# The shared expert's chunks of batches 0 and 1 go first in a fused attention and mixture-of-experts kernel

## The chip, the core and the metric

The program runs on one core of one Trainium2 chip. The metric is the device time of one execution in microseconds (us), lower is better. The engines of the core are called as in the profile: PE (matrix products), ACT (activations and copies), DVE (vector work), POOL (GpSimd vector work) and SP (which only issues DMAs here).

## The reference

The input is `x` with 4 batches of 512 tokens of width 128. A modulated layer norm, attention over the whole batch and a gated residual come first, then a second modulated layer norm and a mixture of experts, with a second gated residual. All is in 32-bit floats. The second half, cut to what matters:

```
h = _layernorm(x) * (1 + cb) + sb
router_probs = softmax(h @ router_w + router_b)              # 8 experts
topk_probs, topk_idx = top_k(router_probs, 2)
weights = zeros_like(router_probs).at[tokens, topk_idx].add(topk_probs)
shared_out = gelu(h @ sw1 + sb1) @ sw2 + sb2                 # one shared expert, hidden width 256
h1 = gelu(einsum('td,edh->teh', h, rw1) + rb1)               # eight routed experts, hidden width 256
expert_out = einsum('teh,ehd->ted', h1, rw2) + rb2
x = x + gb * (shared_out + einsum('ted,te->td', expert_out, weights))
```

Every routed expert is computed for every token, and its hidden activations are scaled by the token's routing weight, which is zero for six of the eight.

## The kernel before, in words

Each engine has a stream of its own, written by hand in program order, and the streams meet only at semaphores; nothing is scheduled by a compiler, so an instruction that waits holds everything behind it on its engine. A semaphore counts completions: `accumulated` at 20 means that twenty second products are done.

The mixture of experts works in *chunks*. A chunk (b, k) is batch b and one half (128 columns) of an expert's hidden layer; k = 0 and 1 are the shared expert, k = 2 to 17 the eight routed ones, so that there are 4 x 18 = 72 chunks. Their place in the order is called position K, 0 to 71. Before, K runs through batch 0, then 1, 2 and 3. A chunk passes through five steps:

- `hidden(K)` on PE: the first product. Every full product is three matmuls (high by high, low by high, high by low part of a split float), at L910, L911 and L912, which show `h_hi,w_hi` and the like for `hidden`.
- `gelus(K)` on ACT (L536, writes `p_sb`, as act_sb is called in the trace).
- `weigh(K)` on DVE, for routed chunks only (L846, writes `pt_sb`): the product with the token's weight for this expert, which has to lie in every partition, in `wb_even` for batches 0 and 2 and in `w_sb` for 1 and 3.
- `split_hi(K)` on ACT (L548, `t_hi`) and `split_lo(K)` on DVE (L854, `t_lo`).
- `accumulate(K)` on PE: the second product, into one of two banks by batch (L910 to L912 with `t_hi` and `t_lo`).

PE issues `hidden(K + 4)` and then `accumulate(K)`. ACT issues `gelus(K + 1)` and then `split_hi(K)`. DVE issues `weigh(K + 1)` and then `split_lo(K)`, with other small work between them. When a batch's last chunk is accumulated, `y_evac` on ACT (L561) reads its bank; it stands on ACT behind `split_hi` of chunk (b + 1, 2).

The routing weights of a batch are made in four stretches. `router(b)` on PE (L999) and `router_logits` on DVE (L659 to L664) give the logits, at positions set by `LOGITS_LATE`. POOL takes the exponential (`ex`, L379; ACT for batch 0). DVE does 18 small `router_steps` (L675), one to three of them beside each chunk from `ROUTE_AT` on, which end in the tile `wst`. Then `w_transposes` on PE (L1010), `weight_rows` on ACT (L554, `wt_rows`), one DMA to `wt_dram` and eight broadcast DMAs back on SP (L302 and L311) bring them to `wb_even` or `w_sb`. `WT_AT` says beside which k of a batch the transposes for the next one stand.

The normalised input of the experts is made late for three of the batches: `norm2` on POOL (L350, L361, L365: a reciprocal root and two passes), `n2_transposes` on PE (L987), `h2_make` on ACT (L482 and L484, `h` and `h_hi`), and `h2_split_lo` on POOL (L383, `h_lo`). `residual` on DVE (L644) ends the attention: PE's `project_out` (L975) for one half batch waits for the residual of the half before it.

Of the kernel before, what the change touches and what calls it, by code (L numbers as in the profile page):

```python
# [15 lines left out]
def adaln_attention_moe(nc, x, early, late, router_b, w1, w2, rb2, out):  # L16
# [34 lines left out]
    ROUTE_STEPS = 18  # L51
    ROUTE_AT = (6, 0)
    WT_AT = (13, 12)

    with ExitStack() as ctx:
# [208 lines left out]
        out_ready = sem("out_ready")  # L264

        block = ctx.enter_context(nc.Block())

# [8 lines left out]
        def weighed(K):  # L276

            b, k = divmod(K, NK)
            return b * (NK - HC) + max(0, k + 1 - HC)

# [54 lines left out]
        def _(pool):  # L335
# [61 lines left out]
            for u in range(U):  # L397
# [14 lines left out]
                if u >= 3:  # L412
                    for e in range(NE * (u - 3) // (U - 3), NE * (u - 2) // (U - 3)):
                        weights_lo(e)
            add_vrow(B - 1)
            norm2(B - 2)
            router_exp(1)
            norm2(B - 1)
            h2_split_lo(1)
            for b in range(2, B):  # L420
# [5 lines left out]
        def _(act):  # L426
# [100 lines left out]
            def gelus(K):  # L527
                b, k = divmod(K, NK)
                act.wait_ge(hidden_ready, K + 1)
                if K >= SL:  # L530
                    if (K - SL) % NK < HC:
                        act.wait_ge(t_hi_ready, K - SL + 1)
                        act.wait_ge(t_lo_ready, K - SL + 1)
                    else:
                        act.wait_ge(weighed_ready, weighed(K - SL))
                act.activation(act_sb[:, K % SL], hid_ps[K % AHEAD][:], ACT.Gelu, bias=b1[:, k // HC, k % HC:k % HC + 1]).then_inc(gelu_ready, 1)  # L536

            def split_hi(K):
                k = K % NK
                if k < HC:  # L540
# [27 lines left out]
            for K in range(B * NK):  # L568
                b, k = divmod(K, NK)
                if 2 <= K + 1 < B * NK:  # L570
# [4 lines left out]
                split_hi(K)  # L575
                if K == 0:
                    weight_rows(0)
# [9 lines left out]
        def _(dve):  # L587
# [67 lines left out]
            def router_logits(b):  # L655
                dve.wait_ge(router_mm, b + 1)
                if b == 0:
                    dve.wait_ge(small_in, 64)
                dve.tensor_tensor(lg[:, b], (o_ps if b else q_ps)[:, 0:T * E].rearrange("p (t e) -> p t e", t=T),  # L659
                                  rb_sb[:, None, :].to_broadcast([P, T, E]), ALU.add).then_inc(logits_ready, 1)  # L660
# [56 lines left out]
            def weights_t(b):  # L717
                dve.wait_ge(wt_rows_ready, b + 1)
                if b >= 2:
                    dve.wait_ge(accumulated, (b - 1) * NK)  # L720
                dve.tensor_copy(wt_t[:, b % 2], a_ps[0:KW, :]).then_inc(wt_t_ready, 1)
# [112 lines left out]
            def weigh(K):  # L834
                b, k = divmod(K, NK)
                if k < HC:
# [4 lines left out]
                if K >= SL:  # L841
                    dve.wait_ge(t_hi_ready, K - SL + 1)
                    dve.wait_ge(t_lo_ready, K - SL + 1)
                elif K == HC:
                    dve.wait_ge(context_ready, U)
                dve.tensor_tensor(t_sb[:, K % SL], act_sb[:, K % SL], wb[b % 2][:, e - 1], ALU.mult).then_inc(weighed_ready, 1)  # L846

            def split_lo(K):
                k = K % NK
                dve.wait_ge(t_hi_ready, K + 1)  # L850
# [21 lines left out]
            for K in range(B * NK):  # L872
                b, k = divmod(K, NK)
                if K == HC - 1:
# [4 lines left out]
                if K + 1 < B * NK:  # L879
                    weigh(K + 1)  # L880
                if b + 1 < B:
                    if k == ROUTE_AT[b > 0]:
                        route = router_steps(b + 1)
                    if k >= ROUTE_AT[b > 0]:
                        next(route, None)
# [7 lines left out]
                if b + 1 < B:  # L893
                    if k >= ROUTE_AT[b > 0] and (b == 0 or k < 5):
                        next(route, None)
# [11 lines left out]
        def _(pe):  # L907
# [151 lines left out]
            def hidden(K):  # L1059
                b, k = divmod(K, NK)  # L1060
                e, c = divmod(k, HC)
# [14 lines left out]
            def accumulate(K):  # L1076
                b, k = divmod(K, NK)
# [44 lines left out]
            hidden(2)  # L1122
            w_transposes(0)
            project_out(U - 1)
            hidden(3)
            for K in range(B * NK):
                b, k = divmod(K, NK)
                n = K + AHEAD
# [46 lines left out]
```

## Time and profile before

| | us |
|---|---|
| two runs | 184.22 and 184.54, median 184.38 |
| the profiled execution, its own time | 183.23 |
| its span, first to last instruction | 181.2 |
| PE busy | 162.3 (90%) |
| DVE busy | 149.6 (83%) |
| ACT busy | 135.4 (75%) |
| POOL busy | 67.1 (37%) |

The profiled execution's own time is 2.03 us longer than its span and 1.15 us shorter than the median of the two runs. The busy shares are means over the whole span; the granted clock of PE over the span was 0.991 of its full 2.4 GHz.

### The profile page before, as it was taken

What the parts mean: (1) busy time and instruction counts of PE and PEld (TensorE: products, weight loads), DVE (VectorE), ACT (ScalarE), POOL (GpSimd) and SP (SyncE); (2) the same over time, 40 slices, a digit from 0 to 9 for tenths busy, and PEclk for the clock granted to TensorE, in tenths of its full rate; (3) what the DMA queues carried; (4) which work ended last, traced back from release to release, by engine and by line L of the source; (5) the groups of instructions that cost most, each with busy time, mean ns of one, the idle gap of its engine ahead of it and who ended that gap; (6) DMA issues with size and microseconds to landing.
All of it is one profiled execution on the core that took longest, in us unless ns stands there. A gap on an engine that the chain in (4) does not pass through costs nothing.

```text
span 181.2 us, 2936 instructions
## 1 busy us (share of the span) xinstructions
PE 162.3 (90%) x781; PEld 132.5 (73%) x781; DVE 149.6 (83%) x385; ACT 135.4 (75%) x254; POOL 67.1 (37%) x69
## 2 busy tenths in 40 slices
PE   0699999999999495967799999999999999999992
PEld 0687888889886464845588887888888887888860
DVE  2898765796699769599999899989999978889971
ACT  2138998979689227737869998888978889978852
POOL 3247595669896408999629000000000000000000
PEclk9999999999999997999999999999999999999999
DMA  5970000000000047000001921008501019400001
GB/s 187 382 323 0 4 0 2 0 0 4 0 2 0 1 176 278 17 0 0 2 0 57 329 86 58 0 4 258 208 4 58 0 24 284 163 31 27 2 0 58
DMA packets 6751, 13.71 MB, mean 76 GB/s; under 512 B 920, under 2 KB 1328, under 8 KB 6480
## 3 DMA queue, kind: packets, MB, share of 16 engines
q1 hardware_dynamic: 6736, 13.54, 21.6%
q8 instruction: 6, 0.10, 0.2%
q14 instruction: 9, 0.07, 0.1%
HBM read 12.42 MB, written 1.11 MB: 75 GB/s over the span
## 4 chain that ended last, share of the span: by engine, by line
PE 51%; DVE 4%; ACT 4%; issue 3%; DMA 3%; DVEq 0%; ACTq 0%
PE bank L910 16%; PE bank L912 16%; PE bank L911 16%; DVE t_lo L854 2%; DMA wb_even<-wt_dram 2%; DVE pt_sb L846 2%; ACT t_hi L548 1%; PE bank L1010 1%; ACT h L482 1%; DMA wt_dram<-wt_rows 1%; ACT p_sb L536 1%; PE bank L1104 1%; PE bank L987 1%; PE bank L1114 0%; PE bank L999 0%
## 5 line engine op out<-in xcount | busy, mean ns | idle before, releaser
L536 ACT ACTIVATE p_sb<-bank,late_sb 128x512 f32<-128x512 f32 x72 | 49.3, 685 | 6.6 <-PE bank L912 5.8
L548 ACT ACTIVATE t_hi<-pt_sb 128x512 fp32r<-128x512 f32 x64 | 40.1, 627 | 12.7 <-DVE pt_sb L846 12.3
L854 DVE TENSOR_TENSOR t_lo<-pt_sb,t_hi 128x512 fp32r<-128x512 f32 x64 | 46.5, 726 | 2.5 <-ACT t_hi L548 2.1
L910 PE MATMUL bank<-t_hi,w_hi 128*128 128x512 f32 x72 | 29.8, 415 | 5.9 <-DVE t_lo L854 3.4
L910 PE MATMUL bank<-h_hi,w_hi 128*128 128x512 f32 x72 | 29.5, 410 | 0.0
L912 PE MATMUL bank<-h_hi,w_lo 128*128 128x512 f32 x72 | 28.7, 399 | 0.0
L911 PE MATMUL bank<-t_lo,w_hi 128*128 128x512 f32 x72 | 28.7, 399 | 0.0
L911 PE MATMUL bank<-h_lo,w_hi 128*128 128x512 f32 x72 | 28.7, 398 | 0.0
L912 PE MATMUL bank<-t_hi,w_lo 128*128 128x512 f32 x72 | 28.6, 398 | 0.0
L846 DVE TENSOR_TENSOR pt_sb<-p_sb,wb_even 128x512 f32<-128x512 f32 x32 | 22.7, 710 | 2.9 <-ACT p_sb L536 1.6
L846 DVE TENSOR_TENSOR pt_sb<-p_sb,w_sb 128x512 f32<-128x512 f32 x32 | 22.0, 687 | 2.8 <-ACT p_sb L536 1.3
L379 POOL TENSOR_TENSOR ex<-euler,le 128x32 f32<-128x32 f32 x3 | 17.6, 5857 | 12.0 <-DVE le L664 11.9
L910 PEld LDWEIGHTS bank<-t_hi,w_hi 128*128 128x128 f32 x72 | 13.6, 189 | 10.9 <-ACT t_hi L548 6.2
L630 DVE TENSOR_REDUCE nmax<-bank 128x1 f32<-128x512 f32 x16 | 10.9, 685 | 9.7 <-PE bank L912 9.5
L912 PEld LDWEIGHTS bank<-h_hi,w_lo 128*128 128x128 f32 x72 | 13.7, 190 | 3.3
L912 PEld LDWEIGHTS bank<-t_hi,w_lo 128*128 128x128 f32 x72 | 13.7, 190 | 3.3
L910 PEld LDWEIGHTS bank<-h_hi,w_hi 128*128 128x128 f32 x72 | 13.7, 190 | 3.0
L911 PEld LDWEIGHTS bank<-h_lo,w_hi 128*128 128x128 f32 x72 | 13.7, 190 | 3.0
L911 PEld LDWEIGHTS bank<-t_lo,w_hi 128*128 128x128 f32 x72 | 13.7, 190 | 2.6
L964 PE MATMUL bank<-pt_sb,n_sb 128*128 128x256 f32 x64 | 15.1, 379 | 0.0
L458 ACT ACTIVATE p_sb<-bank,nmax 128x512 f32<-128x512 f32 x16 | 11.0, 688 | 2.1 <-DVE nmax L630 2.0
L350 POOL TENSOR_TENSOR rstd<-ve,half 128x4 f32<-128x4 f32 x8 | 8.1, 1017 | 11.8 <-DVE ve L599 11.6
(128 smaller groups left out, 280.9 us busy)
## 6 DMA issues: line engine op xcount, KB each, us to landing
wb_even<-wt_dram SPq DMA_DIRECT2D x16, 256.0 KB, 5.1
w_sb<-wt_dram SPq DMA_DIRECT2D x16, 256.0 KB, 4.9
w_sb<-w SPq DMA_DIRECT2D x2, 1152.0 KB, 8.5
x_sb<-x SPq DMA_DIRECT2D x4, 256.0 KB, 4.8
out<-x_sb SPq DMA_DIRECT2D x3, 256.0 KB, 2.0
early_sb<-early SPq DMA_DIRECT2D x1, 386.0 KB, 3.3
out<-x_sb SPq DMA_DIRECT2D x2, 128.0 KB, 1.7
late_sb<-late SPq DMA_DIRECT2D x1, 205.5 KB, 3.8
```

Source lines behind the costliest of these rows:

```text
L350: pool.tensor_tensor(rstd[:, n, b], ve[:, n, b], half[:], ALU.pow).then_inc(rss, 1)
L379: pool.tensor_tensor(ex[:, b], euler[:], le[:, b], ALU.pow).then_inc(router_exp_ready, 1)
L458: act.activation(p_sb[:, t], s_ps[n % 2][:], ACT.Exp, bias=nmax[:, b, t:t + 1], accum_out=rsum[:, b, t:t + 1]).then_inc(probs_ready, 1)
L536: act.activation(act_sb[:, K % SL], hid_ps[K % AHEAD][:], ACT.Gelu, bias=b1[:, k // HC, k % HC:k % HC + 1]).then_inc(gelu_ready, 1)
L548: act.activation(t_hi[:, K % SL], src[:, K % SL], ACT.Copy).then_inc(t_hi_ready, 1)
L630: dve.tensor_reduce(nmax[:, n // T, n % T:n % T + 1], s_ps[n % 2][:], AX.X, ALU.max, negate=True).then_inc(row_max_ready, 1)
L846: dve.tensor_tensor(t_sb[:, K % SL], act_sb[:, K % SL], wb[b % 2][:, e - 1], ALU.mult).then_inc(weighed_ready, 1)
L854: dve.tensor_tensor(t_lo[:, K % SL], src[:, K % SL], full(t_hi[:, K % SL]), ALU.subtract).then_inc(t_lo_ready, 1)
L910: pe.matmul(ps, lhs[0], rhs[0], start=start, stop=False)
L911: pe.matmul(ps, lhs[0], rhs[1], start=False, stop=False)
L912: return pe.matmul(ps, lhs[1], rhs[0], start=False, stop=stop)
L964: i = pe.matmul(c_ps[:, 0:HT * P], n_sb[:, b, k], pt_sb[:, u % 2, k], start=(k == 0), stop=(k == T - 1))
```

## The change

The chunks get a list `SEQ` that gives (b, k) for each position K. Positions 0 to 3 are now the shared chunks of batch 0 and of batch 1; positions 4 to 19 are batch 0's routed chunks, 20 to 35 batch 1's, and from 36 on the order is the old one. Every wait that was counted from 18 chunks per batch is counted from the list. With that:

- POOL's `h2_split_lo(1)` stands ahead of `norm2(2)`, where it stood behind `norm2(3)`.
- PE's `w_transposes(0)` stands behind `accumulate(0)`, where it stood ahead of the last `project_out`, and ACT's `weight_rows(0)` goes one chunk further back.
- The router's logits of all batches go to one bank, at columns of their own, so that the products for batches 1 to 3 no longer wait for the logits before them; `accumulate` of batch 1's first chunk waits for the last residual in place of the last logits.
- The routing steps for batch 2 start at k = 2 of batch 1 and go in twos up to k = 8 (before: from k = 0, in twos up to k = 4); those for batches 1 and 3 keep their k.

```diff
-    ROUTE_AT = (6, 0)
+    ROUTE_AT = (6, HC, 0)
+    ROUTE_TWICE = (NK, 9, 5)
     WT_AT = (13, 12)
...
+        SEQ = [(b, k) for b in range(2) for k in range(HC)] + [(b, k) for b in range(2) for k in range(HC, NK)]
+        SEQ += [(b, k) for b in range(2, B) for k in range(NK)]
+
+        def done(b):
+
+            return SEQ.index((b, NK - 1)) + 1
...
             add_vrow(B - 1)
+            h2_split_lo(1)
             norm2(B - 2)
             router_exp(1)
             norm2(B - 1)
-            h2_split_lo(1)
             for b in range(2, B):
...
             def y_evac(b, cs=slice(0, S)):
 
-                act.wait_ge(accumulated, (b + 1) * NK)
+                act.wait_ge(accumulated, done(b))
...
             for K in range(B * NK):
-                b, k = divmod(K, NK)
+                b, k = SEQ[K]
                 if 2 <= K + 1 < B * NK:
                     gelus(K + 1)
...
                 split_hi(K)
-                if K == 0:
+                if K == 1:
                     weight_rows(0)
                 if b + 1 < B and k == WT_AT[b > 0] + 2:
                     weight_rows(b + 1)
...
-                if b + 1 < B:
-                    if k == ROUTE_AT[b > 0]:
+                if b + 1 < B and K >= 2 * HC:
+                    if k == ROUTE_AT[b]:
                         route = router_steps(b + 1)
...
-                if b:
-                    pe.wait_ge(x1_ready, U)
-                    pe.wait_ge(logits_ready, b)
                 for t in range(T):
-                    i = pe.matmul((o_ps if b else q_ps)[:, t * E:(t + 1) * E], h2[:, b % 2, t * P:(t + 1) * P], router_w, start=True, stop=True)
+                    i = pe.matmul(q_ps[:, (b * T + t) * E:(b * T + t + 1) * E], h2[:, b % 2, t * P:(t + 1) * P], router_w, start=True, stop=True)
...
                 if k == 0 and b == 1:
-                    pe.wait_ge(logits_ready, B)
+                    pe.wait_ge(x1_ready, U)
...
             hidden(2)
-            w_transposes(0)
             project_out(U - 1)
             hidden(3)
...
                 accumulate(K)
+                if K == 0:
+                    w_transposes(0)
                 if k == 3:
                     expert_bias(b)
```

The instructions stand as follows where the prediction speaks of them (the line numbers of the changed program are a few higher). First PE from the end of `hidden(2)`, before; `ident,wst` marks the routing transposes, `late_sb,h2` the router's product, `wv_ga,ct` the last `project_out`:

```order
L912 MATMUL bank2<-h2_hi,w1_lo 128x512
L1010 MATMUL bank4<-ident,wst 104x128 x4
L975 MATMUL bank7<-wv_ga,ct 128x128 x2
L910 MATMUL bank3<-h2_hi,w1_hi 128x512
L911 MATMUL bank3<-h2_lo,w1_hi 128x512
L912 MATMUL bank3<-h2_hi,w1_lo 128x512
L910 MATMUL bank0<-h2_hi,w1_hi 128x512
L911 MATMUL bank0<-h2_lo,w1_hi 128x512
L912 MATMUL bank0<-h2_hi,w1_lo 128x512
L999 MATMUL bank7<-late_sb,h2 128x8 x4
L910 MATMUL bank6<-t_hi,w2_hi 128x512
```

and from the same `project_out`, after:

```order
L982 MATMUL bank7<-wv_ga,ct 128x128 x2
L917 MATMUL bank3<-h2_hi,w1_hi 128x512
L918 MATMUL bank3<-h2_lo,w1_hi 128x512
L919 MATMUL bank3<-h2_hi,w1_lo 128x512
L917 MATMUL bank0<-h2_hi,w1_hi 128x512
L918 MATMUL bank0<-h2_lo,w1_hi 128x512
L919 MATMUL bank0<-h2_hi,w1_lo 128x512
L1003 MATMUL bank5<-late_sb,h2 128x8 x4
L917 MATMUL bank6<-t_hi,w2_hi 128x512
L918 MATMUL bank6<-t_lo,w2_hi 128x512
L919 MATMUL bank6<-t_hi,w2_lo 128x512
L1014 MATMUL bank4<-ident,wst 104x128 x4
```

The transposes of `wst` have moved behind the first accumulation (the three rows into bank6), past the projection, two `hidden` and the router's product.

DVE behind the last layer-norm statistics, before, where `pt_sb` is written by `weigh`, `t_lo` by `split_lo`, and `lg`, `lmax`, `le` are the logits of batch 1:

```order
L599 TENSOR_SCALAR ve<-mv 128x4
L846 TENSOR_TENSOR pt_sb<-p_sb,wb_even 128x512
L659 TENSOR_TENSOR lg<-bank7,rb_sb 128x32
L662 TENSOR_REDUCE lmax<-lg 128x4
L664 TENSOR_TENSOR le<-lg,lmax 128x32
L846 TENSOR_TENSOR pt_sb<-p_sb,wb_even 128x512
L854 TENSOR_TENSOR t_lo<-pt_sb,t_hi 128x512
L721 CAST wt_t<-bank4 72x512
L846 TENSOR_TENSOR pt_sb<-p_sb,wb_even 128x512
L854 TENSOR_TENSOR t_lo<-pt_sb,t_hi 128x512
```

and after:

```order
L606 TENSOR_SCALAR ve<-mv 128x4
L666 TENSOR_TENSOR lg<-bank5,rb_sb 128x32
L669 TENSOR_REDUCE lmax<-lg 128x4
L671 TENSOR_TENSOR le<-lg,lmax 128x32
L861 TENSOR_TENSOR t_lo<-p_sb,t_hi 128x512
L728 CAST wt_t<-bank4 72x512
L853 TENSOR_TENSOR pt_sb<-p_sb,wb_even 128x512
L861 TENSOR_TENSOR t_lo<-p_sb,t_hi 128x512
L853 TENSOR_TENSOR pt_sb<-p_sb,wb_even 128x512
L861 TENSOR_TENSOR t_lo<-pt_sb,t_hi 128x512
```

The first `weigh` now has two more `split_lo` of shared chunks (those that read `p_sb`) around it, one ahead of it and one behind it.

ACT from the second `wt_rows`, which is the one for batch 1, to `y_evac` of batch 0 (the row that writes `x_sb`), before:

```order
L554 ACTIVATE wt_rows<-bank4 8x512
L536 ACTIVATE p_sb<-bank1,late_sb 128x512
L548 ACTIVATE t_hi<-pt_sb 128x512
L536 ACTIVATE p_sb<-bank2,late_sb 128x512
L548 ACTIVATE t_hi<-pt_sb 128x512
L536 ACTIVATE p_sb<-bank3,late_sb 128x512
L548 ACTIVATE t_hi<-p_sb 128x512
L536 ACTIVATE p_sb<-bank0,late_sb 128x512
L548 ACTIVATE t_hi<-p_sb 128x512
L536 ACTIVATE p_sb<-bank1,late_sb 128x512
L548 ACTIVATE t_hi<-pt_sb 128x512
L561 ACTIVATE x_sb<-bank6,gbb2,g_cols 128x512
```

and after:

```order
L561 ACTIVATE wt_rows<-bank4 8x512
L543 ACTIVATE p_sb<-bank3,late_sb 128x512
L555 ACTIVATE t_hi<-pt_sb 128x512
L543 ACTIVATE p_sb<-bank0,late_sb 128x512
L555 ACTIVATE t_hi<-pt_sb 128x512
L543 ACTIVATE p_sb<-bank1,late_sb 128x512
L555 ACTIVATE t_hi<-pt_sb 128x512
L568 ACTIVATE x_sb<-bank6,gbb2,g_cols 128x512
L543 ACTIVATE p_sb<-bank2,late_sb 128x512
```

The distance from `wt_rows` to `y_evac` has shrunk from five chunks to three, and the chunks that read `p_sb` in `split_hi` (batch 1's shared ones) are gone from between them.

## Rows read from the trace of the kernel before

**Rows 1.** windows: stretch, length; busy us of PE, PEld, DVE, ACT, POOL; granted clock; DMA.

```profile
70.00:73.30 3.30, 3.30 (x10) 2.61 (x11) 3.30 (x6) 1.64 (x3) 3.30 (x1) 0.51 0.73 273
...
95.00:170.00 75.00, 75.00 (x334) 60.60 (x333) 68.81 (x146) 65.73 (x111) 4.89 (x1) 1.00 0.29 96
```

**Rows 2.** timeline of PE, positions 19 and 21: start, duration, [idle before <- what ended it].

```profile
102.81 0.39 PE L910 MATMUL bank<-t_hi,w_hi 128*128 128x512 f32 x1
...
105.61 0.39 PE L910 MATMUL bank<-t_hi,w_hi 128*128 128x512 f32 x1
```

**Rows 3.** timeline of PE before that, columns as in Rows 2.

```profile
57.48 0.58 PE L910 MATMUL bank<-h_hi,w_hi 128*128 128x512 f32 x1
...
61.38 0.64 PE L1010 MATMUL bank<-ident,wst 128*104 128x128 f32 x4 [2.85 <-DVE wst L714]
...
64.52 0.48 PE L910 MATMUL bank<-t_hi,w_hi 128*128 128x512 f32 x1
...
70.00 0.76 PE L910 MATMUL bank<-t_hi,w_hi 128*128 128x512 f32 x1 [2.44 <-ACT t_hi L548]
...
73.33 0.48 PE L910 MATMUL bank<-t_hi,w_hi 128*128 128x512 f32 x1
...
83.01 0.47 PE L910 MATMUL bank<-t_hi,w_hi 128*128 128x512 f32 x1 [0.97 <-DVE t_lo L854]
...
93.97 0.60 PE L1010 MATMUL bank<-ident,wst 128*104 128x128 f32 x4
```

**Rows 4.** waits from 57 to 96 us: total us, times, longest.

```profile
PE bank L910 <- DVE t_lo L854: 3.4, 3, 1.5
```

**Rows 5.** timeline of ACT, columns as in Rows 2.

```profile
56.73 0.63 ACT L484 ACTIVATE h_hi<-h 128x512 fp32r<-128x512 f32 x1
...
62.06 0.59 ACT L554 ACTIVATE wt_rows<-bank 8x512 f32<-8x512 f32 x1 [3.29 <-PE bank L1010]
...
95.29 0.59 ACT L554 ACTIVATE wt_rows<-bank 8x512 f32<-8x512 f32 x1
...
101.95 0.76 ACT L561 ACTIVATE x_sb<-bank,gbb,g_cols 128x512 f32<-128x512 f32 x1
...
103.18 0.63 ACT L548 ACTIVATE t_hi<-pt_sb 128x512 fp32r<-128x512 f32 x1
```

**Rows 6.** timeline of POOL, columns as in Rows 2.

```profile
57.98 1.02 POOL L350 TENSOR_TENSOR rstd<-ve,half 128x4 f32<-128x4 f32 x1 [1.36 <-DVE ve L599]
...
60.20 1.07 POOL L365 TENSOR_TENSOR n_sb<-n_mid,rstd 128x512 f32<-128x512 f32 x1
68.67 5.81 POOL L379 TENSOR_TENSOR ex<-euler,le 128x32 f32<-128x32 f32 x1 [7.40 <-DVE le L664]
...
88.04 1.47 POOL L383 TENSOR_TENSOR h_lo<-h,h_hi 128x512 fp32r<-128x512 f32 x1 [0.65 <-ACT h_hi L484]
```

**Rows 7.** timeline of DVE, first chunks, columns as in Rows 2.

```profile
60.29 1.03 DVE L714 TENSOR_TENSOR wst<-wt,wst 128x32 fp32r<-128x32 f32 x1
62.56 0.61 DVE L644 SCALAR_TENSOR_TENSOR x_sb<-bank,rinv,x_sb 128x128 f32<-128x128 f32 x2 [1.24 <-issue]
...
67.35 0.69 DVE L846 TENSOR_TENSOR pt_sb<-p_sb,wb_even 128x512 f32<-128x512 f32 x1 [1.35 <-DMA wb_even<-wt_dram]
...
75.61 1.51 DVE L854 TENSOR_TENSOR t_lo<-pt_sb,t_hi 128x512 fp32r<-128x512 f32 x1 [2.15 <-ACT t_hi L548]
...
82.19 0.68 DVE L854 TENSOR_TENSOR t_lo<-pt_sb,t_hi 128x512 fp32r<-128x512 f32 x1
...
91.99 0.18 DVE L714 TENSOR_TENSOR wst<-wt,wst 128x32 fp32r<-128x32 f32 x1
...
94.52 0.74 DVE L854 TENSOR_TENSOR t_lo<-pt_sb,t_hi 128x512 fp32r<-128x512 f32 x1
```

**Rows 8.** timeline of DVE around the first routed chunk of batch 1.

```profile
100.68 0.69 DVE L846 TENSOR_TENSOR pt_sb<-p_sb,w_sb 128x512 f32<-128x512 f32 x1 [0.56 <-issue]
...
101.40 0.68 DVE L854 TENSOR_TENSOR t_lo<-p_sb,t_hi 128x512 fp32r<-128x512 f32 x1
```

More of the change, by code:

```diff
@@ L276, in weighed @@
         def weighed(K):
-            b, k = divmod(K, NK)
-            return b * (NK - HC) + max(0, k + 1 - HC)
+            return sum(k >= HC for b, k in SEQ[:K + 1])
         @block.sync
@@ L527, in gelus @@
             def gelus(K):
-                b, k = divmod(K, NK)
+                b, k = SEQ[K]
                 act.wait_ge(hidden_ready, K + 1)
                 if K >= SL:
-                    if (K - SL) % NK < HC:
+                    if SEQ[K - SL][1] < HC:
                         act.wait_ge(t_hi_ready, K - SL + 1)
@@ L538, in split_hi @@
             def split_hi(K):
-                k = K % NK
+                k = SEQ[K][1]
                 if k < HC:
@@ L568, in _ @@
             for K in range(B * NK):
-                b, k = divmod(K, NK)
+                b, k = SEQ[K]
                 if 2 <= K + 1 < B * NK:
@@ L658, in router_logits @@
                     dve.wait_ge(small_in, 64)
-                dve.tensor_tensor(lg[:, b], (o_ps if b else q_ps)[:, 0:T * E].rearrange("p (t e) -> p t e", t=T),
+                dve.tensor_tensor(lg[:, b], q_ps[:, b * T * E:(b + 1) * T * E].rearrange("p (t e) -> p t e", t=T),
                                   rb_sb[:, None, :].to_broadcast([P, T, E]), ALU.add).then_inc(logits_ready, 1)
@@ L719, in weights_t @@
                 if b >= 2:
-                    dve.wait_ge(accumulated, (b - 1) * NK)
+                    dve.wait_ge(accumulated, done(b - 2))
                 dve.tensor_copy(wt_t[:, b % 2], a_ps[0:KW, :]).then_inc(wt_t_ready, 1)
@@ L834, in weigh @@
             def weigh(K):
-                b, k = divmod(K, NK)
+                b, k = SEQ[K]
                 if k < HC:
@@ L843, in weigh @@
                     dve.wait_ge(t_lo_ready, K - SL + 1)
-                elif K == HC:
+                if (b, k) == (0, HC):
                     dve.wait_ge(context_ready, U)
@@ L848, in split_lo @@
             def split_lo(K):
-                k = K % NK
+                k = SEQ[K][1]
                 dve.wait_ge(t_hi_ready, K + 1)
@@ L872, in _ @@
             for K in range(B * NK):
-                b, k = divmod(K, NK)
+                b, k = SEQ[K]
                 if K == HC - 1:
@@ L880, in _ @@
                     weigh(K + 1)
-                if b + 1 < B:
-                    if k == ROUTE_AT[b > 0]:
+                if b + 1 < B and K >= 2 * HC:
+                    if k == ROUTE_AT[b]:
                         route = router_steps(b + 1)
-                    if k >= ROUTE_AT[b > 0]:
+                    if k >= ROUTE_AT[b]:
                         next(route, None)
@@ L892, in _ @@
                         router_logits(late)
-                if b + 1 < B:
-                    if k >= ROUTE_AT[b > 0] and (b == 0 or k < 5):
+                if b + 1 < B and K >= 2 * HC:
+                    if ROUTE_AT[b] <= k < ROUTE_TWICE[b]:
                         next(route, None)
@@ L1059, in hidden @@
             def hidden(K):
-                b, k = divmod(K, NK)
+                b, k = SEQ[K]
                 e, c = divmod(k, HC)
@@ L1076, in accumulate @@
             def accumulate(K):
-                b, k = divmod(K, NK)
+                b, k = SEQ[K]
                 e, c = divmod(k, HC)
@@ L1126, in _ @@
             for K in range(B * NK):
-                b, k = divmod(K, NK)
+                b, k = SEQ[K]
                 n = K + AHEAD
```

## The prediction

> **What bounds the kernel now.** I read the page's 40 slices first: PE is busy at 90% of the span and dips only between the attention and the second third of the experts. The windows say the same in numbers: from 95 to 170 us PE is busy for 75.00 of 75.00 us at the full clock, while DVE and ACT have room [rows 1]. What is done before 95 us therefore moves the end one for one, and what comes behind it costs nothing as long as the two products of each chunk are fed. A chunk takes PE 1.40 us there: the accumulations at positions 19 and 21 start at 102.81 and 105.61 [rows 2].
>
> The timeline of PE then gives the losses ahead of that. It stands still for 2.85 us until `wst` is done, and for 2.44 us until the first routed chunk is split [rows 3]; three more waits for `t_lo` make 3.4 us [rows 4]. After the second gap the granted clock is 0.51 over 70.0 to 73.3 us [rows 1], which is the lower of the two levels, 1.2 GHz of 2.4. So some 8.7 us of waiting and about 1.6 us of slow clock (half of 3.3) lie there, and the change aims at the first two gaps. The question is what is late next.
>
> **The change, part by part.** I walk the new order through with the old durations.
>
> *The moved split on POOL.* `hidden(2)` is now batch 1's first shared chunk and needs its `h_lo`. ACT ends `h_hi` at 56.73 + 0.63 = 57.36 [rows 5]; POOL needs 1.47 for the split [rows 6], so `hidden(2)` starts at 58.9 where it started at 57.48 [rows 3]. `norm2(2)` started at 57.98 and its last pass ended at 60.20 + 1.07 = 61.27 [rows 6]; it moves 0.9 us back, to 62.15.
>
> *What that does to DVE.* The last routing step of batch 0 takes 0.18 us by itself and took 1.03 beside POOL's last pass, ending at 61.32, 0.05 behind it [rows 6, 7]: a vector operation with both inputs in SBUF is held until POOL's instruction ends. With POOL's pass 0.9 later, `wst` is done at about 62.2. The Trainium skill, SBUF — State Buffer, "Who interferes with whom", states this as a rule: the port pair that the two engines share is an exclusive lock, held for the whole instruction, and DVE operations with two SBUF inputs contend for it. By that rule the moved split speaks against the change; without it the same sum would end 0.9 lower. The trace agrees with the rule at this place.
>
> *The first accumulation.* DVE's queue then holds the last residual (0.61) and the first `split_lo` (0.68) [rows 7]: `accumulate(0)` starts at 63.6, not 64.52 [rows 3]. PE is there first; its work from 61.38 to 64.52 [rows 3], put behind `hidden(2)`, ends before 63. So the 2.85 us gap is not won but split into a wait for `h_lo` and one for `t_lo`, and 0.9 is left of it.
>
> *The routing rows of batch 0.* The transposes now follow `accumulate(0)`: 64.4 instead of 61.38. From their start to the first `weigh` it took 67.35 - 61.38 = 5.97 us [rows 3, 7], through ACT, the DMA to memory and the broadcast back. The first `weigh` comes at 70.4, three us later. PE has more to do meanwhile, `hidden(5)` to `hidden(7)`, two accumulations and the transposes for batch 2, up to about 69.3. But DVE issues `weigh(4)` ahead of `split_lo(3)`, so the second shared chunk of batch 1 waits for the weights that it doesn't need: 70.4 + 0.6 + 0.68 + 0.1 = 71.8 for `accumulate(3)`, against 73.33 [rows 3]. The gap of 2.44 is replaced by one of about 2.5; the gain here is 1.5.
>
> *Positions 4 to 7.* Before, DVE waited 2.15 us for `t_hi` (ACT was busy with batch 2's input), and its operation then took 1.51 instead of 0.68 beside POOL [rows 7]; position 7 was accumulated at 83.01 [rows 3]. After, the transposes for batch 2 are done before the gap. `split_lo(5)` can start at 74.2: 71.7, two `weigh` and one `split_lo`, and a wait of 0.7 for `t_hi`. POOL's exponential, 5.81 us, starts at 66.1 instead of 68.67 [rows 6], since the logits no longer stand behind a `weigh`; the passes of `norm2(3)` and the split for batch 2 then run from 73.1 to 76.9, again on `split_lo(5)`, `weigh(7)` and `split_lo(6)`. Two of the three held for 1.5 and one free give 78.0, and the logits, `weigh(8)` and `split_lo(7)` (0.6 to 0.7 each) 79.9: position 7 at 80.0, a gain of 3.0. If all three are held it is 2.3, if one is, 3.8. I take the middle, as POOL ran four such instructions in a row before and runs three now.
>
> *Positions 8 to 15.* Here DVE sets the pace, with two and three routing steps beside each chunk: `split_lo(7)` to `split_lo(14)` took 94.52 - 82.19 = 12.33 us [rows 7]. The same stretch now holds all 18 steps in place of 15, three times some 0.1: 0.3 is lost. Position 14 is accumulated at 92.7, the routing transposes for batch 1 start at 94.15 and position 15 is accumulated at 94.5, against 93.97 + 0.36 + 2 x 1.40 = 97.1 before [rows 3].
>
> *A new wait at position 19.* `WT_AT` still counts k, so the transposes for batch 1 stand at position 15 where they stood at 13, while the first chunk that needs them stays at position 20. Before, 8.1 us passed from the transposes at 93.97 to the end of `split_lo(19)` at 102.08, with `weigh(20)` ahead of it [rows 3, 8], and PE wanted it at 102.81 [rows 2]: a spare of 0.7. DVE already waited 0.56 for these weights [rows 8]. Now PE is at `accumulate(19)` 0.4 + 4 x 1.40 = 6.0 us behind the transposes. The wait is 8.1 + 0.1 - 6.0 = 2.2; it is 1.6 if ACT takes the copy 0.68 behind the transposes, as for batch 0, and not 1.32 [rows 3, 5]. I take 2.1.
>
> *A second new wait at position 21.* `y_evac(0)` reads the bank of batch 0 behind its last accumulation, which is now position 19 and was 17. It stands on ACT behind `split_hi(20)`, ahead of `gelus(22)` and `split_hi(21)`. From its start to the end of that `split_hi` it takes 103.18 + 0.63 - 101.95 = 1.86 [rows 5]. With the accumulation before it (0.9) and the `split_lo` behind it (0.7, some 0.2 more for the `weigh` ahead), `accumulate(21)` comes 3.7 to 3.9 us behind `accumulate(19)` instead of 2.8: 0.9 to 1.1, I take 1.0.
>
> *What costs nothing.* The logits in one bank take two waits away that were over when reached; the routing steps for batch 2 start two positions later and end at the same k, beside PE at its bound. The stores and broadcasts of the later batches keep their places.
>
> **The sum.** -3.0 + 0.3 + 2.1 + 1.0 = +0.4 us. Against the profiled execution's 183.23 that is 183.6; the median of the runs is 1.15 higher, 184.38, and gives 184.8. With the bounds above, -3.8 to -2.3 and +2.8 to +3.6, the forecast's own range is 183.4 to 185.7. Two per cent, 3.7 us, is about what a measurement of this kernel can tell from no change, and I forecast no change.
>
> **The rivals.** *The holds fall into idle time (faster).* Of the 3.4 us that PE waited for `t_lo` my walk keeps about 1.9. DVE now has an idle stretch of 2 us before 70.4, and POOL has one split fewer to do behind the exponential. If POOL's passes meet DVE only while it waits, the 1.9 go too: 182.9. For it speaks that POOL's exponential holds nobody; against it, that it ends at 72, when DVE is busiest. The late waits stay, because the transposes move with PE.
>
> *The clock falls at the late waits (slower).* PE's gap of 2.44 us was followed by the stretch at 0.51, the gap of 2.85 was not [rows 1, 3]. The new waits at positions 19 and 21, 2.1 and 1.0 us within five, lie where nothing else hides a slower PE. If they are followed by such a stretch, half of 3.3 us is lost: 184.8 + 1.6 = 186.4. A fall at the first gap, near 70, would cost a third of that, as DVE is behind there anyway. The Trainium skill, TensorE: Matmul & The Clock Gate, "What's actually happening", has the throttled clock as the default that only recent activity lifts. By that rule each new gap can bring the low level back; the trace agrees in one of two gaps.
>
> **How the numbers follow.** The forecast has 0.6, each rival 0.2. The range takes in the rivals' times with some of their spread: 182.4 to 186.6. Faster by over 2% (below 180.7) needs the first rival and late waits that don't come: 0.06. Slower by over 2% (above 188.1) needs the low clock at several gaps: 0.05. Within 2%: 0.89.
>
> **What would show it.** Right, if PE waits for `t_lo` for about two us at position 19, behind a `weigh` that waits for the broadcast, and for about one at 21 with `y_evac` ahead on ACT; if the first `weigh` comes near 70.4 and position 7 near 80.0. Wrong, if the weights of batch 1 are there before PE is (then it is faster by the 2 to 3 us that I take back), or if `wst` is done at 61.3 in spite of the moved split.

## The result and the profile after

The changed kernel takes 183.82 us in the median of its runs, the kernel before 183.14 in the runs made beside it: the ratio is 1.0065, with a 95% interval of 1.0051 to 1.008. That is 1.2 us slower by the ratio (0.9 to 1.5), while the two medians lie 0.68 apart. The forecast was no change, +0.4 us, 184.8 with a range of 182.4 to 186.6. The two runs that it started from, 184.22 and 184.54, are slow ones among the 42 now on record for the kernel before (181.39 to 185.09), and the ratio compares fast runs alone. The span of the profiled execution went from 181.2 to 182.2 us.

This execution runs 0.29 us ahead of the one of before at the last product that both have in common in the old order (its start is 55.64 against 55.93), so 0.29 is added wherever its times are set beside those of before. Positions and lines are as described, the line numbers up to seven higher (up to nine in some experiments). First the windows (stretch, length, busy us of PE, PEld, DVE, ACT and POOL, granted clock, DMA share, GB/s):

```profile
71.90:75.20 3.30, 3.30 (x10) 2.60 (x9) 3.30 (x3) 3.27 (x7) 3.14 (x4) 0.53 0.87 327
102.60:105.90 3.30, 3.30 (x10) 2.60 (x9) 2.04 (x6) 2.65 (x5) 0.00 (x0) 0.53 0.75 281
95.00:170.00 75.00, 72.93 (x317) 58.59 (x316) 66.56 (x143) 62.38 (x106) 1.05 (x1) 0.98 0.29 96
```

Before, PE had no gap from 95 to 170 us and the full clock [rows 1]. Now it stands still for 2.07 us of that stretch, and its clock is at half (1.2 of 2.4 GHz) in most of these two stretches of 3.3 us: once near 72, as before, and once more near 103, which is new. PE's timeline shows where:

```profile
58.52 0.47 PE L917 MATMUL bank<-h_hi,w_hi 128*128 128x512 f32 x1 [0.98 <-issue]
...
63.13 0.47 PE L917 MATMUL bank<-t_hi,w_hi 128*128 128x512 f32 x1 [0.70 <-DVE t_lo L861]
...
63.89 0.60 PE L1014 MATMUL bank<-ident,wst 128*104 128x128 f32 x4
...
71.44 0.47 PE L917 MATMUL bank<-t_hi,w_hi 128*128 128x512 f32 x1 [2.15 <-ACT t_hi L555]
...
79.77 0.42 PE L917 MATMUL bank<-t_hi,w_hi 128*128 128x512 f32 x1
...
93.87 0.60 PE L1014 MATMUL bank<-ident,wst 128*104 128x128 f32 x4
...
102.14 0.47 PE L917 MATMUL bank<-t_hi,w_hi 128*128 128x512 f32 x1 [2.07 <-ACT t_hi L555]
...
104.29 0.63 PE L917 MATMUL bank<-t_hi,w_hi 128*128 128x512 f32 x1
...
106.56 0.40 PE L917 MATMUL bank<-t_hi,w_hi 128*128 128x512 f32 x1
```

These are `hidden(2)`, `accumulate(0)`, the transposes of batch 0's routing rows, positions 3 and 7, the transposes for batch 1, and positions 19, 20 and 21. The gap of 2.85 us ahead of the routing rows [rows 3] is gone (0.98 and 0.70 stand in its place), position 7 comes three us earlier, and position 19 waits. The first and the last of the last three rows start 4.42 us apart, where two chunks took 2.80 before [rows 2]. A `t_hi` named as what ended a wait is here only the last of a chain: DVE's timeline has the first link.

```profile
57.45 0.99 DVE L606 TENSOR_SCALAR ve<-mv 128x4 f32<-128x4 f32 x1
...
60.83 1.03 DVE L721 TENSOR_TENSOR wst<-wt,wst 128x32 fp32r<-128x32 f32 x1
...
70.00 0.69 DVE L853 TENSOR_TENSOR pt_sb<-p_sb,wb_even 128x512 f32<-128x512 f32 x1 [2.33 <-issue]
...
72.42 1.53 DVE L853 TENSOR_TENSOR pt_sb<-p_sb,wb_even 128x512 f32<-128x512 f32 x1
73.87 1.52 DVE L861 TENSOR_TENSOR t_lo<-pt_sb,t_hi 128x512 fp32r<-128x512 f32 x1
75.32 1.76 DVE L853 TENSOR_TENSOR pt_sb<-p_sb,wb_even 128x512 f32<-128x512 f32 x1
77.00 0.68 DVE L861 TENSOR_TENSOR t_lo<-pt_sb,t_hi 128x512 fp32r<-128x512 f32 x1
...
100.70 0.69 DVE L853 TENSOR_TENSOR pt_sb<-p_sb,w_sb 128x512 f32<-128x512 f32 x1 [2.32 <-issue]
```

The first `weigh` of batch 1 (last row) started behind 2.32 us of idle time, against 0.56 [rows 8]. The row names nothing that ended it (`issue`); that it was the broadcast of the weights, the first experiment shows. The three rows from 72.42 on are held beside POOL's passes and the split for batch 2, the fourth is free. POOL and ACT (the last row of ACT is `y_evac`):

```profile
57.15 1.26 POOL L390 TENSOR_TENSOR h_lo<-h,h_hi 128x512 fp32r<-128x512 f32 x1 [0.82 <-ACT h_hi L491]
...
60.74 1.07 POOL L372 TENSOR_TENSOR n_sb<-n_mid,rstd 128x512 f32<-128x512 f32 x1
65.60 5.43 POOL L386 TENSOR_TENSOR ex<-euler,le 128x32 f32<-128x32 f32 x1 [3.79 <-DVE le L671]
```

```profile
95.15 0.59 ACT L561 ACTIVATE wt_rows<-bank 8x512 f32<-8x512 f32 x1
...
103.25 0.78 ACT L568 ACTIVATE x_sb<-bank,gbb,g_cols 128x512 f32<-128x512 f32 x1 [1.20 <-PE bank L919]
```

### The profile page after: what moved, and what is told of

It is laid out like the page before. It is cut to its first block, busy times and chain, and to the rows that moved or that the text cites. A ratio compares the mean times of both kernels' runs of the same rounds, so it can differ in the third digit from the quotient of the medians.

```text
span 182.2 us, 2935 instructions
## 1 busy us (share of the span) xinstructions
PE 163.9 (90%) x781; PEld 133.3 (73%) x781; DVE 149.0 (82%) x385; ACT 135.3 (74%) x254; POOL 66.1 (36%) x69
## 3 DMA queue, kind: packets, MB, share of 16 engines
HBM read 12.42 MB, written 1.11 MB: 74 GB/s over the span
## 4 chain that ended last, share of the span: by engine, by line
PE 67%; DVE 15%; ACT 7%; issue 7%; DMA 1%; POOL 1%; DVEq 0%; ACTq 0%
PE bank L917 18%; PE bank L919 17%; PE bank L918 17%; PE bank L971 5%; PE bank L958 3%; ACT p_sb L543 3%; ACT t_hi L555 2%; DVE t_lo L861 2%; DVE is_top L682 2%; DMA x_sb<-x 1%; DVE pt_sb L853 1%; DVE x_sb L651 1%; DVE stats L597 1%; PE bank L928 1%; PE bank L982 1%
## 5 line engine op out<-in xcount | busy, mean ns | idle before, releaser
L861 DVE TENSOR_TENSOR t_lo<-pt_sb,t_hi 128x512 fp32r<-128x512 f32 x64 | 45.3, 707 | 1.1 <-ACT t_hi L555 0.8
L917 PE MATMUL bank<-h_hi,w_hi 128*128 128x512 f32 x72 | 30.2, 420 | 1.0 <-issue 1.0
L919 PE MATMUL bank<-t_hi,w_lo 128*128 128x512 f32 x72 | 29.2, 405 | 0.0
L853 DVE TENSOR_TENSOR pt_sb<-p_sb,wb_even 128x512 f32<-128x512 f32 x32 | 23.8, 744 | 4.0 <-issue 2.3
L386 POOL TENSOR_TENSOR ex<-euler,le 128x32 f32<-128x32 f32 x3 | 16.7, 5581 | 10.1 <-DVE le L671 10.1
L971 PEld LDWEIGHTS bank<-pt_sb,n_sb 128*128 128x128 f32 x64 | 11.5, 190 | 1.2
```

Of the source, the lines that this page charges most:

```text
L386: pool.tensor_tensor(ex[:, b], euler[:], le[:, b], ALU.pow).then_inc(router_exp_ready, 1)
L861: dve.tensor_tensor(t_lo[:, K % SL], src[:, K % SL], full(t_hi[:, K % SL]), ALU.subtract).then_inc(t_lo_ready, 1)
L917: pe.matmul(ps, lhs[0], rhs[0], start=start, stop=False)
L919: return pe.matmul(ps, lhs[1], rhs[0], start=False, stop=stop)
L971: i = pe.matmul(c_ps[:, 0:HT * P], n_sb[:, b, k], pt_sb[:, u % 2, k], start=(k == 0), stop=(k == T - 1))
```

## The experiments

To compare kernels in their traces I use one length: from the start of `hidden(2)` to the start of batch 0's output transposes on PE, which stand behind position 22. In the changed kernel it is 108.89 - 58.52 = 50.37 us; in the kernel before, reckoned from the same product, 49.13. What follows is PE at its bound in nearly every kernel. All at a glance, with the waits of PE and the distance from `accumulate(19)` to `accumulate(21)` in us; the first column is PE's wait while the first routing weights are on their way, which stands ahead of position 2 before, 3 in the changed order and 4 where the split goes first. Waits, distances and lengths are those of one profiled execution each.

| kernel | wait at the first weights | position 19 waits | 19 to 21 | length | ratio to before (95%) |
|---|---|---|---|---|---|
| before | 2.44 | 0 | 2.80 | 49.13 | 1 |
| changed | 2.15 | 2.07 | 4.42 | 50.37 | 1.0065 (1.0051 to 1.008) |
| changed, second time | 2.15 | 2.13 | 4.42 | 50.42 | one run, 184.03 us |
| routing rows of batch 1 earlier | 2.13 | 0 | 3.83 | 47.42 | 0.9948 (0.992 to 0.9975) |
| bank read later | 2.18 | 1.76 | 2.88 | 48.53 | 1.0019 (0.9986 to 1.0053) |
| both | 2.29 | 0 | 2.80 | 46.48 | 0.9879 (0.9839 to 0.9919) |
| first rows earlier | 1.29 | 1.90 | 4.41 | 48.69 | 0.9976 (0.9947 to 1.0005) |
| split first | 1.35 | 2.22 | 3.91 | 49.75 | 1.0048 (1.0015 to 1.008) |
| both, POOL's passes later | 2.11 | see below | see below | 45.72 | 0.9925 (0.9891 to 0.9958) |
| both, first rows earlier | 1.31 | 0 | 2.80 | 44.80 | 0.978 (0.9737 to 0.9824) |
| all four edits | 0.69 | 0 | 2.80 | 44.78 | 0.9771 (0.9733 to 0.9809) |

**The wait at position 19: routing rows of batch 1 earlier.**

```diff
-    ROUTE_AT = (6, HC, 0)
+    ROUTE_AT = (4, HC, 0)
-    WT_AT = (13, 12)
+    WT_AT = (11, 12)
```

> The routing steps of batch 1 begin two chunks earlier (k = 4) and its transposes stand at position 13 again, as in the kernel before; all else is as changed. My theory: the wait of 2.07 us at position 19 comes from the broadcast of batch 1's weights, so it goes, as the transposes come about 2.7 us earlier against PE's work. The second wait, for the read of batch 0's bank at position 21, was covered by the slow clock in the changed kernel and now shows with about 1.0 us. The full clock stays over 100 to 106 us, or falls only for a part of it. Net gain 1.5 to 2.8 us: a ratio to the kernel before near 0.99 to 0.995. Rival: DVE's own load sets position 19 (all 18 routing steps lie beside chunks 6 to 12 now, which costs DVE there), and the wait moves to positions 8 to 13: no gain, ratio 1.004 to 1.009 as in the changed kernel.

The ratio is 0.9948, the wait at 19 is gone, and position 21 waits nearly as long as expected. Of PE's timeline, the second of these rows is position 21:

```profile
101.35 0.39 PE L917 MATMUL bank<-t_hi,w_hi 128*128 128x512 f32 x1
103.78 0.47 PE L917 MATMUL bank<-t_hi,w_hi 128*128 128x512 f32 x1 [0.87 <-DVE t_lo L861]
```

So the wait at 19 was the broadcast of batch 1's weights, and DVE could bear the routing steps two chunks earlier. In the profiled execution the clock stayed full, near 72 too, which the window shows against 0.53 above:

```profile
71.90:75.20 3.30, 3.30 (x19) 2.75 (x18) 3.30 (x4) 3.27 (x7) 3.14 (x4) 1.00 0.82 305
```

Position 7 is no earlier for that: it comes 21.40 us behind `hidden(2)` here and 21.25 in the changed kernel. DVE is what is late at that place, not PE.

**The wait at position 21: bank read later, alone and with the first edit.**

```diff
-                if b and k == 2:
+                if b and k == (4 if b == 1 else 2):
                     y_evac(b - 1)
```

> The read of batch 0's bank on ACT goes two chunks back, behind the split of chunk (1, 4) in place of (1, 2); all else is as changed. My theory: the term of 1.0 us for position 21 is real but stands behind the slow clock that follows the wait at position 19; with the clock at half there PE has no gap at 21, so little is won: 0 to 0.3 us, the ratio to the kernel before stays 1.003 to 1.008. Rival: the two waits add up as the prediction's sum has it, and 1.0 us is won: ratio near 1.001, and accumulate(21) comes 2.8 us behind accumulate(19) in place of 4.4.

> Both edits: batch 1's routing steps and transposes two chunks earlier, and the read of batch 0's bank two chunks later. My theory: both late waits of the prediction's sum are gone, with the slow clock behind them, and the gain of the walk over positions 0 to 15 (3.0 less 0.3 us) stays to the end: 2.3 to 3.2 us faster than before, ratio 0.982 to 0.988, and PE runs at the full clock from 80 us on. Rival one (DVE sets position 19): ratio 1.0 or above. Rival two (the gain at position 7 is one of the order in which chunks stand and is given back by DVE's steps over positions 8 to 15): ratio 0.992 to 1.0.

Alone, the edit won 0.8 us by the ratio (1.0065 to 1.0019, though the intervals touch) and 1.84 us of the length. My theory gave it 0.3 at most and fell; its rival named a ratio near 1.001 and a distance of 2.8, and came. PE's timeline, positions 19 and 21, and the window behind the wait:

```profile
102.19 0.47 PE L917 MATMUL bank<-t_hi,w_hi 128*128 128x512 f32 x1 [1.76 <-ACT t_hi L555]
...
105.07 0.39 PE L917 MATMUL bank<-t_hi,w_hi 128*128 128x512 f32 x1
```

```profile
102.60:105.90 3.30, 3.30 (x16) 2.67 (x15) 3.30 (x11) 3.15 (x7) 0.00 (x0) 1.00 0.83 309
```

The clock did not fall behind the wait of 1.76 in this execution. That the bank read's place has to do with it is not shown, since the clock of one kernel differs between executions (next experiment). With both edits PE runs from 80 us on with gaps of 0.92 us at most and none behind 88 until the last batch is put out, and the length is 2.65 us under that of before: the 3.0 less 0.3 that the prediction's walk gave to positions 0 to 15. The ratio of 0.9879 is 2.2 us.

**Does the clock always fall at position 19? The changed kernel, profiled a second time.**

> The changed kernel once more, unchanged: a second profiled execution. The first one had a granted clock at half (1.2 of 2.4 GHz) for 3.3 us behind the wait of 2.07 us at position 19, and accumulate(21) came 4.42 us behind accumulate(19). My theory: the two waits are fixed by the order, the clock is not, since waits of 2.13 and 2.29 us at the first weigh were followed by the full clock in two runs and waits of 2.15 and 2.18 by half of it in two others. The wait at 19 is 2.0 to 2.1 us again; if the clock stays full behind it, accumulate(21) comes 3.6 to 3.9 us behind accumulate(19), with a gap of 0.8 to 1.1 ahead of it, as the prediction had it. Rival: the wait at 19 always brings the clock down, and the distance is 4.3 to 4.5 us again.

The rival came: wait 2.13, distance 4.42, and the same two stretches at half, the later one in this window:

```profile
102.70:106.00 3.30, 3.30 (x9) 2.61 (x9) 1.96 (x6) 2.58 (x5) 0.00 (x0) 0.51 0.85 271
```

Two executions don't settle it, though, and the runs on record say no. Of the 44 executions of the changed kernel listed with the result, each with its mean granted clock, eleven lie at 0.978 to 0.981 like the two profiled ones, but ten lie at 1.000 and 17 more at 0.995 to 0.997. One such stretch alone gives 0.991 in the kernel before. So more than half of the executions had no such stretch while PE was at work, and the two profiled ones are not typical. The eleven take 184.13 us in the median and the ten 183.73, so the two stretches together go with some 0.4 us.

**Where does the first gap come from? First rows earlier.**

```diff
+                if K == 0:
+                    w_transposes(0)
                 accumulate(K)
-                if K == 0:
-                    w_transposes(0)
```

> PE transposes batch 0's routing rows ahead of the first accumulation, not behind it; all else is as changed. My theory: the rows were ready at 61.9 us, and PE waits 0.70 us for t_lo there, so the transposes (0.6 us) fit into that wait; the copy on ACT, the DMA and the broadcast all come 1.3 to 1.5 us earlier, the first weigh with them (70.0 to about 68.6), and PE's wait ahead of position 3 falls from 2.15 to 0.6 to 0.9 us. Net gain over the changed kernel 0.7 to 1.4 us, since POOL's held passes stay where they are: ratio to the kernel before 0.998 to 1.003. Rival: DVE sets the pace from position 3 to 14 by its own amount of work and POOL's passes meet more of it; the first weigh comes earlier, position 14 does not: ratio 1.005 to 1.008 as changed.

The transposes fit into PE's wait, and the wait at position 3 fell to 1.29 (first and last row), not to the 0.6 to 0.9 that I expected:

```profile
62.50 0.62 PE L1014 MATMUL bank<-ident,wst 128*104 128x128 f32 x4
63.34 0.47 PE L917 MATMUL bank<-t_hi,w_hi 128*128 128x512 f32 x1 [0.23 <-DVE t_lo L861]
...
69.85 0.47 PE L917 MATMUL bank<-t_hi,w_hi 128*128 128x512 f32 x1 [1.29 <-ACT t_hi L555]
```

1.6 us were won by the ratio (1.0065 to 0.9976) and 1.68 of the length, a little more than expected. Of the 2.8 us by which the change moved these transposes back (61.38 [rows 3] to 63.89 + 0.29), 1.6 was the place behind the first accumulation, with nothing bought for it.

**Split first.** DVE issues `split_lo(3)` ahead of `weigh(4)`.

```diff
+                if K == 2 * HC - 1:
+                    split_lo(K)
                 if K + 1 < B * NK:
                     weigh(K + 1)
...
-                if K != HC - 1:
+                if K not in (HC - 1, 2 * HC - 1):
                     split_lo(K)
```

> DVE issues the low split of position 3 ahead of the weigh of position 4, so that batch 1's second shared chunk no longer stands behind the wait for the weights; all else is as changed. My theory: accumulate(3) comes some 2 us earlier, but the first weigh does not; PE's wait moves from position 3 to position 4 and is shorter by the chunk that PE has done meanwhile, 1.2 to 1.5 us in place of 2.15. DVE comes out of it 0.6 us ahead (one split less behind the first weigh). Net gain 0.2 to 0.6 us, ratio to the kernel before 1.003 to 1.006. Rival: position 3 is what costs there, and 1.5 to 2.0 us are won: ratio 0.995 to 0.998.

The trace is as the theory had it: the wait goes to position 4 and is 1.35, the length is 0.62 shorter. The ratio of 1.0048 lies in the expected range, but its interval takes in the 1.0065 without the edit. What the profile shows beside that is position 21 without the half clock (positions 19 and 21, and the window behind the wait):

```profile
102.35 0.47 PE L919 MATMUL bank<-t_hi,w_hi 128*128 128x512 f32 x1 [2.22 <-ACT t_hi L555]
...
106.26 0.47 PE L919 MATMUL bank<-t_hi,w_hi 128*128 128x512 f32 x1 [0.87 <-DVE t_lo L861]
```

```profile
102.60:105.90 3.30, 2.79 (x12) 1.90 (x11) 2.17 (x7) 2.58 (x5) 0.00 (x0) 1.00 0.92 333
```

The wait at 19 is the longest of all, the clock stays full, and the bank read shows as a wait of its own, 0.87: a distance of 3.91, 1.1 more than two chunks. With the half clock it is 4.42, 1.6 more, without any gap at 21. The slow PE and the wait do not add up: half of the 3.3 us is 1.65 by estimate, and the slow work fills the time in which PE would have waited.

**The split alone, in the kernel before.**

```diff
             add_vrow(B - 1)
+            h2_split_lo(1)
             norm2(B - 2)
             router_exp(1)
             norm2(B - 1)
-            h2_split_lo(1)
```

> The kernel before, with one part of the change alone: POOL splits batch 1's input ahead of the normalisation of batch 2. My theory: POOL's last pass of that normalisation ends 0.9 us or more later, holds DVE's last routing step of batch 0 until its end, and the first accumulation comes about as much later; of that 0.2 to 0.5 us is won back near position 6, where POOL has one split fewer to do. The time goes up by 0.2 to 0.8 us, ratio 1.001 to 1.004, and the step that writes wst ends within 0.1 us of POOL's last pass. Rival: DVE's last step is not held by POOL's pass but by its own chain; wst is done at 61.3 us as before, and the time is the same or lower, ratio 0.996 to 1.0.

The ratio is 0.9978 (0.9944 to 1.0011): no loss, and my theory's 1.001 to 1.004 is at its edge. Its mechanism is there all the same. DVE's `ve`, 0.17 us long before, lies beside POOL's split, and the step that writes `wst` ends at 62.25, 0.04 behind POOL's last pass and 0.93 later than before (POOL and DVE):

```profile
57.53 1.29 POOL L383 TENSOR_TENSOR h_lo<-h,h_hi 128x512 fp32r<-128x512 f32 x1 [0.83 <-ACT h_hi L484]
...
61.14 1.07 POOL L365 TENSOR_TENSOR n_sb<-n_mid,rstd 128x512 f32<-128x512 f32 x1
```

```profile
57.81 1.03 DVE L599 TENSOR_SCALAR ve<-mv 128x4 f32<-128x4 f32 x1
...
61.22 1.03 DVE L714 TENSOR_TENSOR wst<-wt,wst 128x32 fp32r<-128x32 f32 x1
...
75.10 0.69 DVE L854 TENSOR_TENSOR t_lo<-pt_sb,t_hi 128x512 fp32r<-128x512 f32 x1 [0.72 <-ACT t_hi L548]
```

The last row shows where it comes back: the `t_lo` that took 1.51 us behind a wait of 2.15 [rows 7] is free and waits 0.72. Not all of that need be the edit's doing. The half clock lies near 63 to 66 us in this execution, ahead of the first routed chunk, and not at 70.0 to 73.3 [rows 1]. Before, ACT waited 1.32 us for batch 2's transposes, which PE made in its slow stretch, and that held up the `t_hi` for which DVE waited; here ACT finds them done (`h` of batch 2, before and then in this run):

```profile
73.61 0.78 ACT L482 ACTIVATE h<-bank,cols,cb 128x512 f32<-128x512 f32 x1 [1.32 <-PE bank L987]
...
73.11 0.77 ACT L482 ACTIVATE h<-bank,cols,cb 128x512 f32<-128x512 f32 x1
```

The profiled execution gains 1.7 us, the runs 0.4 (from a gain of 1.0 to a loss of 0.2); it is also the shortest of its twelve, 181.40 with a median of 181.83. What the edit alone gives back, apart from the moved half clock, stays open.

**What do the three held operations cost? POOL's passes later, on top of both edits.** `norm2(3)` and the split for batch 2 wait on POOL, and the work on PE, ACT and DVE that hangs on them follows.

```diff
-    H2_LATE = ((B - 2, 3), (B - 1, 9))
-    LOGITS_LATE = ((B - 3, 0), (B - 2, 5), (B - 1, 12))
+    H2_LATE = ((B - 2, 3), (B - 1, 18))
+    LOGITS_LATE = ((B - 3, 0), (B - 2, 5), (B - 1, 24))
...
             router_exp(1)
+            router_exp(2)
+            pool.wait_ge(accumulated, 14)
             norm2(B - 1)
-            for b in range(2, B):
-                h2_split_lo(b)
-                router_exp(b)
+            h2_split_lo(2)
+            h2_split_lo(3)
+            router_exp(3)
...
```

> On the kernel with both late waits taken away (routing rows of batch 1 earlier, read of batch 0's bank later): POOL's normalisation of batch 3 and its split for batch 2 wait until 14 chunks are accumulated, and the transposes, the copies and the logits of batch 3 stand at positions 18 to 25 in place of 9 to 13. The same work is done, later. It prices the prediction's term for positions 4 to 7: three DVE operations held beside POOL's passes take 1.53, 1.52 and 1.77 us in place of 0.68, 2.8 us too long. My theory: position 7 is late by these holds, so it comes 2.0 to 2.7 us earlier, and the end with it; behind position 14 the same passes hold operations that PE does not wait for. Ratio to the kernel before 0.973 to 0.979, against 0.988 without this edit. Rival one: ACT's work for batch 2 or the weights set positions 4 to 7 as well, and 0.5 to 1 us is won (0.982 to 0.985). Rival two: DVE has no lead behind position 14, and PE waits there for what was won: 0.986 to 0.99.

This version gains nothing at the end, but it tells much. Without the holds position 7 is 1.9 us earlier than with both edits alone, just under the theory's price. The three operations are 2.8 us too long, but some 0.7 of that stood where DVE otherwise waits for `t_hi`, as it does here:

```profile
74.34 0.69 DVE L863 TENSOR_TENSOR t_lo<-pt_sb,t_hi 128x512 fp32r<-128x512 f32 x1 [0.72 <-ACT t_hi L557]
```

The gain lasts up to the transposes for batch 1; of the length 0.76 is left. The ratio is 0.9925 against 0.9879 without the edit: no gain, and whether it is a loss isn't clear, as the intervals overlap. PE's waits for `t_lo` and `t_hi` behind position 14, and a row of PE's own work:

```profile
94.81 0.47 PE L919 MATMUL bank<-t_hi,w_hi 128*128 128x512 f32 x1 [0.76 <-DVE t_lo L863]
...
97.10 0.47 PE L919 MATMUL bank<-t_hi,w_hi 128*128 128x512 f32 x1 [0.22 <-ACT t_hi L557]
...
100.99 0.47 PE L919 MATMUL bank<-t_hi,w_hi 128*128 128x512 f32 x1 [0.86 <-DVE t_lo L863]
...
107.33 0.95 PE L1005 MATMUL bank<-late_sb,h 128*128 128x8 f32 x8
```

The same passes hold the same kind of operation behind position 14, and PE waits 1.84 us there, as the second rival said. What neither the theory nor its rivals named is the last row: the router's product for batch 3, 0.95 us, stood between chunks at which PE waits for DVE and now stands where PE has no waits. That this takes the rest of the length's gain is argued from its place, not tested.

**The edits together.** First both edits with the first rows earlier, then the split first as well.

> The changed kernel with three edits: routing rows and transposes of batch 1 two chunks earlier, the read of batch 0's bank two chunks later, and batch 0's routing rows transposed ahead of the first accumulation. Measured by themselves, the first two together gave a ratio of 0.988 to the kernel before, and the third moved the changed kernel from 1.0065 to 0.998, 1.5 us earlier at position 14. My theory: the early gain reaches the end now that nothing waits at 19 and 21, so it adds up: ratio 0.977 to 0.982. Rival: with the earlier weights DVE runs into POOL's passes or ACT's copies of batch 2 at positions 4 to 7 and only part is kept: 0.983 to 0.988.

> The same three edits, and DVE's low split of position 3 ahead of the weigh of position 4. By itself that edit moved position 14 by 0.3 us and the ratio from 1.0065 to 1.005. My theory: it adds 0.2 to 0.4 us to the three edits: ratio 0.974 to 0.981, and PE's longest wait behind 62 us is under 1.2 us. Rival: with the weights 1.4 us earlier PE is no longer early at position 3, and the edit gives nothing more: the same ratio as with three edits, within 0.001.

The gains add up to 0.978; the fourth edit gives 0.9771, within 0.001, and the same length within 0.02 us, so its rival holds. PE's waits from 57 to 115 us in the version with all four (total, times, longest):

```profile
PE bank L919 <- DVE t_lo L861: 3.9, 5, 1.0
PE bank L919 <- issue: 1.0, 1, 1.0
```

It takes 178.78 us in the median, 4.2 us less than the kernel before by the ratio, 5.4 less than the changed one, and its mean granted clock is 1.000 in the profiled execution.

## Why the prediction was right, and where it was off

The forecast of no change held, and the steps went the way that was forecast. The loss that was measured, 1.2 us, is clear of noise and about three times the +0.4 of the sum. The time itself, 184.8 against 183.82, came near partly by luck: it started from 184.38, where 42 runs have a median of 183.14, and the loss was larger than forecast. Times of after are given with the 0.29 added.

*The moved split and the first accumulation.* `hidden(2)` was forecast at 58.9 and came at 58.8, the end of `wst` at 62.2 (62.15), `accumulate(0)` at 63.6 (63.42). The hold is shown in two kernels, by `ve` at 0.99 and 1.03 us against 0.17, and by `wst` ending within 0.05 us of POOL's pass. The rule of the Trainium skill, SBUF — State Buffer, "Who interferes with whom", agrees for `wst`, which has both inputs in SBUF; it does not for POOL's exponential, which held nothing (see the end). As a price for the end, the 0.9 that I ascribed to the split is not shown: alone, the moved split costs nothing that the runs can tell.

*Positions 3 and 7.* First `weigh` 70.4 (70.29), `accumulate(3)` 71.8 (71.73), position 7 at 80.0 (80.06): a gain of 2.95 for the forecast 3.0. Of the three operations that I named, two were held and one was free, the middle case. A third hold, on `weigh(6)`, stood in the place of the wait of 0.7 for `t_hi`, so that `split_lo(5)` began at 74.16 for the forecast 74.2; that these two are alike in length is luck. The run without the holds has the wait and puts the price of the holds at position 7 at 1.9 us.

*Positions 8 to 15.* The routing transposes for batch 1 were forecast at 94.15 and came at 94.16; the loss there was 0.3 to 0.4. With both late waits taken away, 2.65 us of the early gain reach the output transposes.

*Position 19.* Forecast 2.1, measured 2.07 and 2.13, through the chain that was named: `wt_rows` at 95.15, the weights at 100.70. Taking the cause away took the wait away.

*Position 21* is the term that was mis-sized in the profiled executions: 1.0 in the sum, 1.62 there. Its mechanism is right: in two kernels with the full clock the read of the bank shows as a wait of 0.87 and makes the distance 1.03 and 1.11 longer. In the profiled executions of the changed kernel this sign does not show, as PE is busy at half the clock. The sum left the half clock out, and the slower rival had it at half of 3.3 us, 1.65, on top. Neither had how the two combine: the slow PE fills the wait, and the pair costs about the larger of the two. -2.95 + 0.34 + 2.07 + 1.62 gives +1.1; `accumulate(21)` is 1.2 us later than before (106.85 against 105.61). With the full clock at 21, as in more than half of the executions, the same sum is +0.5, an estimate. That the ratio also says 1.2 is therefore in part luck: the two profiled executions themselves lie 0.76 apart (183.23 and 183.99), and what makes up the rest in the runs stays open.

*The rivals.* That the holds fall into idle time did not happen, but for the 0.7: PE's waits for `t_lo` fell from 3.4 [rows 4] to 2.4 in all, and the three held operations met DVE busy. The fall of the clock at the late wait did happen in the profiled executions, and cost 0.5 to 0.6 us there, not 1.65; the runs with and without falls lie 0.4 apart. Its price at the first gap, put at a third, was nothing in the changed order: position 7 is as early with it as without.

*What stays open* is when the clock falls. Behind gaps of 2.15, 2.18, 2.07, 2.13 and 1.90 us it did, behind 2.11, 2.13, 2.29, 1.76 and 2.22 it did not, and the same kernel has executions with and without falls. So neither the length of the gap nor the order of instructions decides alone. Open too is why the 42 runs of the kernel before spread over 3.7 us and the changed kernel's 43 over 1.5.

## What to carry to other kernels

When chunks change places, go through every number that is counted in chunks of a batch (`WT_AT`, the place of `y_evac`): such an offset was a distance to a deadline, and the change moved the deadline without it. Here three numbers of that kind (6 to 4 and 13 to 11 for the routing rows, 2 to 4 for the read of the bank) turned a loss of 1.2 us into a gain of 2.2. A wait and a slow clock at one place cost about the larger of the two here, not their sum. Before a trace is compared with another, see where the clock was low in each: another execution of the same kernel may not have that stretch.

## What was not expected of the hardware

The stretches at half clock in which PE was at work were all some 3.4 us long (72.1 to 75.5 and 102.8 to 106.2 in the changed kernel, 63.1 to 66.5 with the split alone), whatever the gap ahead of them. They came at the same places in two profiled executions of one kernel, and by the mean granted clock (0.995 or more) not at all in 27 other executions of it. POOL's exponential, 5.4 to 5.9 us long, slowed none of DVE's splits: `t_lo` took 0.67 to 0.75 us beside it, where POOL's passes made it 1.5.
